# Graph layer on one core: source ranges of three blocks with spilled edges from a table

## The diff under test

A range is now three blocks, so there are 17 ranges and still 64 slots of each for a super. An edge whose rank in its range is 64 or more gets a second rank among all such edges of its super, at most 32 of them. Their table row and their key are put out by a second permutation, the rows of four supers are fetched by one indirect DMA, and one more matmul in `weigh` adds them. The general path is taken only if a super spills more than 32. The table's rows are laid out by block, then partition, then relation. A pair goes through in three chunks (five while the table is written), 16 double blocks of the table instead of 13 are made ahead of the first pair, and one pair instead of two runs beside the rest of the table. The order of VectorE's work for a pair and the rings (KR, HCH) go with it.

```diff
-    NS, SJ, SQ, SK, SW, GR = 128, 7, 25, 2, 32, 4
+    NS, SJ, SQ, SK, SW, GR = 128, 7, 17, 3, 32, 4
     CAP = P // 2
+    XC = P // GR
+    assert XC == SW
     NPR, PT = NS // 2, 2 * SJ
     NGR = NS // GR
-    KR, HCH, GB, MB = 28, ((0, 13), (13, SQ)), -(-SQ // 2), 9
+    KR, HCH, GB, MB = 22, ((0, 9), (9, SQ)), -(-SQ // 2), 9
...
-    EARLY, SLOTS = 13, 35
+    EARLY, SLOTS = 16, 50
...
-    CHUNKS = [((0, 2), (2, 4), (4, 6), (6, 8), (8, 10), (10, 12), (12, GB)) if n < T_PAIRS else
-              ((0, 3), (3, 6), (6, 9), (9, 11), (11, GB)) for n in range(NPR)]
+    CHUNKS = [((0, 2), (2, 4), (4, 6), (6, 8), (8, GB)) if n < T_PAIRS else ((0, 3), (3, 6), (6, GB)) for n in range(NPR)]
     STREAM = [(n, c) for n in range(NPR) for c in range(len(CHUNKS[n]))]
-    weigh_at = [2 if n >= T_PAIRS else 4 for n in range(NPR)]
-    sum_at = (0, 0, 3, 4)
-    def sort_pair(n, c, ahead, first, table, rest):
+    weigh_at = [1 if n >= T_PAIRS else 4 for n in range(NPR)]
+    sum_at = (0, 0, 1, 2)
+    def sort_pair(n, c, ahead, first, rest):
         if n == 0:
             return first.get(c)
-        return n + ahead if n + ahead < NPR and c == (table if n < T_PAIRS else rest) else None
-    permuted = lambda n, c: sort_pair(n, c, 2, {0: 1, 3: 2}, 1, 0)
-    turned = lambda n, c: sort_pair(n, c, 2, {1: 1, 4: 2}, 3, 1)
-    ranked = lambda n, c: sort_pair(n, c, 3, {2: 2, 5: 3}, 5, 2)
+        return n + ahead if n + ahead < NPR and c == rest else None
+    permuted = lambda n, c: sort_pair(n, c, 2, {0: 1, 2: 2}, 0)
+    turned = lambda n, c: sort_pair(n, c, 2, {1: 1, 3: 2}, 1)
+    spilled = lambda n, c: sort_pair(n, c, 2, {4: 2}, 2)
+    ranked = lambda n, c: sort_pair(n, c, 3, {4: 3}, 2)
+    spilled_late = lambda n, c: 1 if (n, c) == (0, 1) else None
+    ranked_early = lambda n, c: 2 if (n, c) == (0, 2) else None
...
+    FETCHES = PALL + NGR
+    fetches, tile_time = [], []
+    due = 0.0
+    for i in range(FETCHES):
+        at = FIRST + (LAST - FIRST) * i / FETCHES
+        four = i - len(tile_time)
+        spills = four < NGR and starts[2 * four + 1] <= at or len(tile_time) == PALL
+        at = max(at, starts[2 * four + 1]) if spills else at
+        mark = min((mark for mark in marks if mark[0] >= due), default=marks[-1], key=lambda mark: abs(mark[0] - at))
+        due = mark[0] + LEAST
+        fetches.append((mark, four if spills else None))
+        if not spills:
+            tile_time.append(max(at, mark[0]))
...
+        vals = sb("vals", [P, NS, SJ, 4], F16)
...
+            def fetch_spilled():
+                w = fetch_at_mark()
+                b = w % 2
+                pool.wait_ge(s_xwin, w + 1)
+                if w >= 2:
+                    pool.wait_ge(s_fl, w - 1)
+                pool.indirect_dma_start(
+                    out=msg_x[:, b, :], out_offset=None, in_=table,
+                    in_offset=bass.IndirectOffsetOnAxis(ap=spill_row[:, b:b + 1], axis=0),
+                ).then_inc(s_gx[b], 16)
...
-                        rows = table[:, :].rearrange("(p t r) d -> p t (r d)", t=NT, r=R)[:, 2 * i:2 * i + n, :]
+                        rows = table[:, :].rearrange("(t p r) d -> p t (r d)", t=NT, r=R)[:, 2 * i:2 * i + n, :]
...
+            def take_spilled(g):
+                act.wait_ge(s_xz, g + 1)
+                w = g // 2
+                if w >= 2:
+                    act.wait_ge(s_xwin, w - 1)
+                act.copy(spill_z[:, w % 2, :], ps[6][:, 480:484]).then_inc(s_xzev, 1)
...
+                if turned(n, c):
+                    take_rel(turned(n, c))
+                if spilled(n, c) and spilled(n, c) % 2 == 1:
+                    take_spilled(spilled(n, c))
...
+                dve.tensor_scalar(spill_mask[:, :], rank[:, :], float(CAP), None, ALU.is_ge).then_inc(s_mask, 1)
+            def sort_spilled(g):
+                dve.wait_ge(s_srank, g + 1)
+                dve.wait_ge(s_relrow, g + 1)
+                dve.wait_ge(s_mask, g + 1)
+                step(dve.scalar_tensor_tensor(spill_rank[:, g, :], ps[6][:, 448:448 + PT], 1.0, spill_mask[:, :], ALU.add, ALU.mult))
+                if g >= 1:
+                    dve.wait_ge(s_xz, g)
+                dve.tensor_tensor(spill_hot[:, :, :], repeat(iota_slot[:, 1:XC + 1], PT), spread(spill_rank[:, g, :], XC),
+                                  ALU.is_equal).then_inc(s_shot, 1)
+            def spilled_rows(w):
+                b = w % 2
+                dve.wait_ge(s_xzev, w + 1)
+                z = spill_z[:, b, :].rearrange("p (o v) -> p o v", o=1).to_broadcast([P, 2, 4])
+                step(dve.tensor_tensor(spill_terms[:, :, :], z, spill_coef[:, :, :], ALU.mult))
+                if w >= 2:
+                    dve.wait_ge(s_gx[b], 16 * (w // 2))
+                    dve.wait_ge(s_fl, w - 1)
+                step(dve.tensor_reduce(spill_sum[:, :], spill_terms[:, :, :], AX, ALU.add))
+                dve.tensor_copy(spill_row[:, b:b + 1], spill_sum[:, 0:1])
+                step(dve.tensor_scalar(win_x[:, b, :], iota_own[:, :], spill_sum[:, 1:2], -1.0, ALU.subtract, ALU.is_equal))
+                dve.nop(nofuse=True).then_inc(s_xwin, 1)
...
-            KFIRST = 13
+            KEYS_AT = (0, 5, 11, SQ)
...
             for n in range(NPR):
+                ahead, sorting = n + 1 < NPR, n >= 1 and n + 2 < NPR
+                if sorting:
+                    sort_slots(n + 2)
+                    sort_values(n + 2)
+                    if n + 3 < NPR:
+                        sort_ranges(n + 3)
+                if ahead:
                     source_hots(n + 1, 0)
                 if n % 2 == 0 and n >= 4:
                     add_sums(n // 2 - 1)
-                if n + 1 < NPR:
-                    key_hots(n + 1, 0, KFIRST)
-                if n + 3 < NPR:
-                    sort_slots(n + 3)
-                    sort_values(n + 3)
-                if n + 4 < NPR:
-                    sort_ranges(n + 4)
-                for m in sums_in[n + 1] if n + 1 < NPR else ():
+                if ahead:
+                    key_hots(n + 1, KEYS_AT[0], KEYS_AT[1])
+                if n + 2 < NPR:
+                    sort_spilled(n + 2)
+                if ahead:
+                    source_hots(n + 1, 1)
+                for m in sums_in[n + 1] if ahead else ():
                     gathered_hots(m)
-                if n + 1 < NPR:
-                    source_hots(n + 1, 1)
-                    key_hots(n + 1, KFIRST, SQ)
-                if n == 0:
-                    gathered_indices()
-                if n == NPR - 4:
-                    step(dve.tensor_reduce(excess[:, 2:3], rank[:, :, :].rearrange("p n c -> p (n c)"), AX, ALU.max))
-                    step(dve.tensor_scalar(excess[:, 2:3], excess[:, 2:3], float(1 - CAP), None, ALU.add))
+                if ahead:
+                    key_hots(n + 1, KEYS_AT[1], KEYS_AT[2])
+                if n % 2 == 1 and n + 2 < NPR:
+                    spilled_rows((n + 1) // 2)
+                if ahead:
+                    key_hots(n + 1, KEYS_AT[2], KEYS_AT[3])
...
+            def rank_spilled(g):
+                pe.wait_ge(s_zev, g + 1)
+                pe.wait_ge(s_mask, g + 1)
+                pe.matmul(ps[6][:, 448:448 + PT], tri[:, :], spill_mask[:, :], start=True, stop=False)
+                to = ps[6][:, 448:448 + PT].rearrange("p (s j) -> p s j", j=SJ)
+                of = spill_mask[:, :].rearrange("p (s j) -> p s j", j=SJ)
+                for j in range(SJ - 1):
+                    n = SJ - 1 - j
+                    last = pe.matmul(to[:, :, j + 1:], ones[:, :], of[:, :, j:j + 1].to_broadcast([P, 2, n]), start=False,
+                                     stop=j == SJ - 2)
+                last.then_inc(s_srank, 1)
+            def permute_spilled(g):
+                pe.wait_ge(s_shot, g + 1)
+                pe.wait_ge(s_relrow, g + 1)
+                if g >= 2:
+                    pe.wait_ge(s_xzev, g // 2)
+                for j in range(SJ):
+                    for a in range(2):
+                        at = (g % 2 * 2 + a) * XC
+                        last = pe.matmul(ps[6][at:at + XC, 480:484], spill_hot[:, a * SJ + j, :], vals[:, 2 * g + a, j, :],
+                                         start=j == 0, stop=j == SJ - 1)
+                last.then_inc(s_xz, 1)
...
+                pe.wait_ge(s_gx[g % 2], 16 * (g // 2 + 1))
+                pe.wait_ge(s_xwin, g + 1)
...
+                        pe.matmul(target_bank(k)[0:D, 0:GR * SW], msg_x[:, g % 2, :], win_x[:, g % 2, :], start=False, stop=False)
...
-                for k in pieces(n, c, (0, 1, 2)):
+                for k in pieces(n, c, range(6)):
                     piece(k)
+                if turned(n, c):
+                    rank_spilled(turned(n, c))
+                    sort_turn(turned(n, c))
+                if spilled(n, c):
+                    permute_spilled(spilled(n, c))
+                if ranked_early(n, c):
+                    sort_ranks(ranked_early(n, c))
```

(120 more changed lines are left out.)

## The computation

```python
def reference(x, src, dst, edge_type_16, L0_gnn_weight):   # x 6250 x 64, 200000 edges sorted by dst, weight 16 x 64 x 64
    def _L0_gnn_ref(feat, weight, src, dst, etypes):
        num_rels = weight.shape[0]
        h_src = feat[src]
        msg = jnp.zeros((h_src.shape[0], weight.shape[2]), dtype=feat.dtype)
        for r in range(num_rels):
            mask = etypes == r
            msg = msg + h_src * mask[:, None].astype(feat.dtype) @ weight[r]
        return jax.ops.segment_sum(msg, dst, num_segments=feat.shape[0])
    h = jnp.maximum(_layernorm(x, axis=-1), 0.0)
    return x + _L0_gnn_ref(h, L0_gnn_weight, src, dst, edge_type_16)
```

## Where the time went without the edit

| what | value |
| --- | --- |
| median of 3 runs | 1267.32 us |
| profiled execution, its own time | 1274.56 us |
| span of the profiled execution | 1272.8 us |
| TensorE matmuls busy | 1183.9 us, 93% |
| VectorE busy | 972.4 us, 76% |
| ScalarE busy | 497.2 us, 39% |
| GpSimd busy | 712.2 us, 56% |
| granted TensorE clock, mean | 0.991 |

### Profiler output for the unedited kernel

One profiled execution on the slowest core, in us unless ns is written; L12 is line 12 of the kernel. 1 busy time (PEld: TensorE's weight loads), 2 busy tenths in 40 slices (PEclk: granted clock), 3 DMA queues, 4 the chain that ended last, 5 costly groups with the idle time before them and its releaser, 6 DMA issues.

```text
span 1272.8 us, 41624 instructions
## 1 busy us (share of the span) xinstructions
PE 1183.9 (93%) x16806; PEld 728.0 (57%) x16806; DVE 972.4 (76%) x2609; ACT 497.2 (39%) x1227; POOL 712.2 (56%) x696
## 2 busy tenths in 40 slices
PE   3899899999999999999999999999999999999997
PEld 1444466666556565655655655566556556565655
DVE  7955788778778877777878777787887788778873
ACT  4766333333333333433333333333333333333332
POOL 2400666566656665656665656666566566665640
PEclk9999999999999999999999999999999999999999
DMA  6956212221222222122212222221222222221211
GB/s 200 361 231 258 65 56 75 74 75 48 73 74 51 69 74 73 49 74 75 69 52 74 73 55 67 74 74 48 74 74 74 63 59 74 75 73 48 75 43 53
DMA packets 40043, 108.99 MB, mean 86 GB/s; under 512 B 15917, under 2 KB 15919, under 8 KB 36780
## 3 DMA queue, kind: packets, MB, share of 16 engines
q1 hardware_dynamic: 13566, 55.53, 12.8%
q0 software_dynamic: 21344, 21.90, 8.8%
q10 hardware_dynamic: 4942, 28.88, 5.7%
HBM read 78.56 MB, written 27.70 MB: 83 GB/s over the span
## 4 chain that ended last, share of the span: by engine, by line
PE 88%; issue 5%; ACT 2%; DVE 2%; DMA 2%; another core or an unknown queue 1%; POOL 0%; ACTq 0%; SPq 0%; DVEq 0%; POOLq 0%
PE ps L1045 46%; PE ps L1030 22%; PE ps L1067 5%; PE ps L1081 4%; PE ps L942 3%; PE ps L975 3%; PE ps L983 1%; PE ps L969 1%; PE ps L989 1%; DMA w_cat<-weight 1%; ACT u L546 1%; DVE h_sb L906 1%; ACT u L592 1%; DMA table<-u 1%
## 5 line engine op out<-in xcount | busy, mean ns | idle before, releaser
L475 POOL DMA_INDIRECT u<-table,row_idx x667 | 689.0, 1033 | 479.9 <-PE ps L1045 215.2
L1045 PE MATMUL ps<-u 64*64 64x512 bf16 x9600 | 633.3, 381 | 23.2 <-issue 17.8
L783 DVE TENSOR_SCALAR u<-iota_key,z_sb 128x512 bf16<-128x512 f16 x1600 | 493.2, 373 | 173.4 <-PE ps L1045 157.4
L592 ACT CAST u<-ps 128x384 bf16<-128x384 f32 (+1 forms) x832 | 346.7, 473 | 528.9 <-PE ps L1030 426.4
L1045 PEld LDWEIGHTS ps<-u 64*64 64x64 bf16 x9600 | 284.3, 106 | 274.5 <-issue 114.1
L1030 PE MATMUL ps<-parts,u 128*128 128x192 bf16 x3136 | 326.5, 248 | 16.8 <-issue 12.6
L1030 PEld LDWEIGHTS ps<-parts,u 128*128 128x128 bf16 x3136 | 250.2, 99 | 92.0 <-issue 75.2
L773 DVE TENSOR_SCALAR u<-u,node_id 128x1664 bf16<-128x1664 f16 (+2 forms) x256 | 155.3, 648 | 8.4 <-DMA u<-rel_dram 8.4
L803 DVE TENSOR_TENSOR accT<-accT,ps 128x32 f32 x240 | 45.0, 188 | 61.7 <-DVE accT L803 17.8
L601 ACT COPY u<-ps 128x512 f32<-128x512 f32 x128 | 69.5, 602 | 33.0 <-PE ps L1045 18.7
L732 DVE TENSOR_TENSOR u<-iota_slot,rank 128x896 f16<-128x896 f16 x64 | 69.9, 1093 | 2.2
(11 more groups left out here) (90 smaller groups left out, 377.9 us busy)
## 6 DMA issues: line engine op xcount, KB each, us to landing
u<-rel_dram SPq DMA_DIRECT2D x64, 800.0 KB
table<-u ACTq DMA_DIRECT2D x24, 1024.0 KB, 5.1
u<-table,row_idx POOLq DMA_INDIRECT x667
rel_dram<-rel_row SPq DMA_DIRECT2D x64, 6.2 KB
x_sb<-x SPq DMA_DIRECT2D x2, 448.0 KB
out<-h_sb SPq DMA_DIRECT2D x3, 224.0 KB
out<-h_sb ACTq DMA_DIRECT2D x3, 224.0 KB
table<-u ACTq DMA_DIRECT2D x1, 512.0 KB, 3.1
```

The source lines that it names most:

```text
L475: pool.indirect_dma_start(out=msg_p[:, b, j, :], out_offset=None, in_=table, in_offset=bass.IndirectOffsetOnAxis(ap=row_idx[:, j, m:m + 1] ...
L592: act.copy(msg_s[:, u % MB, 0:width, :].rearrange("p q c -> p (q c)"), ps[gather_bank(u)][:, 0:width * ROW]).then_inc(s_gev, 1)
L783: dve.tensor_scalar(khot[:, v % KR, :], iota_key[:, :], z_sb[:, n % 3, 1, q:q + 1], None, ALU.is_equal).then_inc(s_khot, 1)
L1045: last = pe.matmul(ps[3 + a][half * D:(half + 1) * D, :], msg_s[rows, u % MB, q % 2, part * D:(part + 1) * D], khot[rows, v % KR, :], star ...
```

## A guess before measuring

TensorE was taken as the bound: 2.25 us saved a pair less 0.15 us of stalls, 2.1 us over 63 pairs, is 132 us; 1267 - 132 + 7 lost at the start = 1142 us, range 1115 to 1175.

## Timing with the edit

The kernel now needs 3.6% more time.

The kernel after takes 1312.57 us (median of 9 runs, 1309.93 to 1318.87), the kernel before 1267.06 us (10 runs): a ratio of 1.0362 (95% interval 1.0341 to 1.0382), so the change costs 45.5 us. The profiled execution took 1314.84 us, its span is 1313.1 us.

What follows compares the result with a forecast made beforehand.

Steps and rivals of the forecast that it cites:

- TensorE bounds the long stage: From 600 to 800 us, TensorE was taken as the bound: busy 189.38 of 200 us, VectorE 157.13.
- Eight ranges fewer save 2.85 us of a pair, and net of the spill's work 2.25 us are left: Segment sums on TensorE: 48 fewer matmuls at 59 ns a pair save 2.85 us; about 2.25 us net of added matmuls.
- The spill's small matmuls: Added on TensorE each pair: seven rank matmuls, 0.35 us, and fourteen permuting matmuls, 0.35 us, for the spilled edges.
- the gather: TensorE's gather in each pair was to keep its 49 matmuls, as there are still 49 blocks.
- A pair of the kernel before is 18.3 us of TensorE's work, and after it 16.0: Long stage: 10.9 pairs in 200 us give 18.3 us each; 2.25 us less makes 16.0 us.
- 0.15 us of new stalls a pair: Allowance in each pair for new stalls, with VectorE close behind TensorE; leaves 2.1 us gained a pair.
- The strongest way to slower: Sort chain, ranks to fetched rows, overruns three chunks; TensorE waits over 2.5 us more a pair, near 1290 us; slower 0.03.
- The start gives back 7 us: While the table is written, it ends no earlier and one pair instead of two runs under it: about 7 us lost.

## Review

### Why the prediction was wrong

The main cause of the measured outcome is that GpSimd's indirect fetches hold up TensorE's instructions, and that the change put them closer together. With all fetches left out the kernel after takes 982.35 us and the kernel before 1140.27: the change's own work is a gain of 158 us. The fetches cost the kernel before 127 us and the kernel after 330 us. The difference of 203 us turns the gain into a loss of 45.

- **TensorE bounds the long stage**: right. It is busy 189 of 200 us before and, slowed by its own stalls, 173 after; without fetches it is busy 200.00 of 200 us in both kernels.
- **Eight ranges fewer save 2.85 us of a pair, and net of the spill's work 2.25 us are left**: the mechanism was right and the size somewhat low. From the start of the sixth pair to that of the 56th, one takes 16.11 us before and 13.36 us after when nothing is fetched, 2.75 us less. Counted from each matmul's start to the next one's, the segment sums fell from 8.82 to 5.98 us of a pair, 2.84 less, just as forecast. The spill's small matmuls were over-priced, 0.44 us instead of 0.70, and the gather, which was to stay as it was, took 0.30 us less.
- **A pair of the kernel before is 18.3 us of TensorE's work, and after it 16.0**: this step failed. 18.27 us was not all work: 2.16 of it was already the price of the fetches (16.11 us without). The prediction read the stretch's average, 189.38 busy of 200, as full load, gave the idle time without a semaphore no cause, and let 0.15 us of new stalls a pair stand for everything else. In the kernel after, the price is 5.40 us of a pair (18.76 against 13.36). Set against the same matmuls without fetches, 3.9 us of it lie in intervals of 0.45 us and more from one matmul's start to the next: 6.5 of them a pair, and none without fetches. Only 2.39 us of a pair show as idle time, because a matmul's record runs on into such an interval and counts as busy. Most of the rest is the half clock, at which TensorE is busy for 1.86 us of a pair.
- **Why the same fetches cost more**: their number hardly changed (667, then 699), but the work beside them shrank. GpSimd needs about 1.25 us for a fetch (0.95 and 0.30 to the next). The 10.9 fetches of a pair (699 over 64) take it 13.65 us, and TensorE's work for a pair is 13.36 us; before, 10.4 fetches took 13.0 us beside 16.11. So they have no room to stand apart any more, and the share of fetches that follow each other at once in runs of three or more rose from 31% to 60%. That the spacing matters is shown: put in fours, the fetches of the kernel before alone made it 1460.52 us, from 1267; with every second one left out, the kernel after took 1007.07 us. But the change also planned them closer: each fetch waits for a mark in the work of other engines, and the code that picks the marks lowered the least distance between two, in its own estimate of time, from 1.1 us to 0.6 (`LEAST`). Before, no two marks stand closer than 1.1 us; after, 48% of them do. How much of the closing up comes from this and how much from the shorter pair is not shown: no run put the 1.1 us back.
- **The strongest way to slower, a sort chain that doesn't fit three chunks, with over 2.5 us more of waiting in a pair**: not what happened. Between 150 and 1230 us, idle time behind a semaphore is 31.0 us, 15.2 before. With five chunks in place of three the kernel after was slower still, 1335.48 us (1.049 times the kernel before on the same chip). The prediction named no way to slower through the fetches.
- **The start gives back 7 us**: too little. When the table is written, at about 125 us, the kernel before begins its third pair and the kernel after its second, a whole pair of some 18 us behind. Without fetches the kernel after is still 4.2 us behind when the sixth pair begins (177.3 against 173.1 us), though it takes 2.75 us less for each.

What remains open: how a fetch holds TensorE's instructions up, whether by GpSimd's issuing of it or by its transfers. The old least distance between marks, a pause between fetches, or fewer and larger ones, weren't tried.

### What to carry to other kernels

An engine that is "off the path" can slow the bound engine without any semaphore between them. Before a gain on the bound engine is added up, look at the idle time that no wait explains, see which other engine is active whenever it occurs (and whether it stops when that engine does), and ask whether that engine's work still has room beside the shorter stage, and whether the change plans it closer together. Running the kernel once with the suspect's work left out gives its whole price, which the visible gaps understate: here 138 us of idle time between 150 and 1230 us, and an estimated 56 us lost there to the half clock (half of the 112 us that TensorE was busy at it), stood for 330 us.

### What the runs showed of the hardware

- TensorE's instructions come late while GpSimd issues indirect DMAs: three to five matmuls with their weight loads every 0.73 us, where fourteen take 0.38 us undisturbed. 295 of 297 gaps in the kernel after (0.45 us and more, no semaphore) begin within 1.5 us of the start of a fetch (which 85% of the time does), and no trace has one from 100 us to the first fetch or later than 2 us after the last; without fetches there is none at all.
- The effect isn't proportional: 365 fetches cost about 25 us, 699 about 330 us. A run's first and second fetch do little (0.02 and 0.05 gaps each when they come in fours), its third and fourth much (0.70 and 1.08).
- The gaps are not the reloading of TensorE's code. The trace has 123 packets of 16 KB on the instruction queue q8, 1.1 us each; they cover 11% of the time from 150 to 1230 us, and 9% of the time that lies in intervals of 0.35 us and more between the starts of two TensorE instructions. Without fetches the queue brings the same 123 packets, and there is no gap. The row is that of the page of the kernel after, with the packets, the MB and the share of 16 engines.

```profile
q8 instruction: 123, 2.02, 0.6%
```

- The Trainium skill's page "Runtime: NRT & Kernel Launch", section "Instruction fetch mechanics", says that an engine's code is refilled in blocks of 16 KiB and that the cost of a boundary is mostly hidden. This trace agrees on both (2.02 MB in 123 packets, and no more gaps under them than elsewhere).
- The granted clock fell from 1.00 to 0.50 (2.4 to 1.2 GHz) 29 times between 150 and 1230 us in the kernel after. TensorE hadn't stopped before these falls (its longest idle stretch there is 1.09 us), but it was thinly busy: in the 2 us ahead of a fall 0.55 of the time (median), against 0.87 on the average. The Trainium skill's page "TensorE: Matmul & The Clock Gate", section "What's actually happening", has the clock follow how busy TensorE has recently been; the trace agrees, with 119.4 us at half clock after the change and 13.7 before, and none without fetches from 150 to 930 us.
